# A graph and mixture network on one core: zero products on TensorE, and a norm finished in two batches

## What was changed

- The plan gets a stage "spin" on TensorE: products of a zero tile with a zero tile of 256 columns, added to an unused half of the gate's bank, three to a block for blocks 448 to 452, two for 453 to 465, none for 466 to 477, two again for 478 to 487. Behind the loop, after the graph sum's transposes, come 24 more.
- The opening of the gate's bank becomes a stage of its own, at block 448.
- The second norm's moments are taken in two batches: tiles 0 to 15 at block 414, tiles 16 to 24 at block 449. The norm of the first 16 tiles runs at blocks 417 to 445, two tiles every four blocks; the other 9 follow from block 451, two tiles to a block. Its intermediate lies in another buffer.
- The addition of the second norm's bias ("shift") moves from blocks 416 to 432 to blocks 334 to 350.
- The gate's turn and sum come one block earlier behind its flip (1 and 3 blocks, where it was 2 and 4).

```diff
+NORMED0 = (0, 16, T)
+SPIN = (3, 2, 0, 2)
+SPIN_TAIL = 24
...
     for k in range(5):
-        put("shift", k, pace(MLP, T - 1) - 20 + 4 * k)
-    for i in range(0, T, 2):
-        put("last", i, min(pace(MLP, T - 1) + 15 + i // 2, EBLK))
+        put("shift", k, pace(QUERY, T - 1) + 14 + 4 * k)
+    half = NORMED0[1]
+    for i in range(0, half, 2):
+        put("last", i, pace(MLP, half - 1) + 17 + 2 * i)
+    for i in range(half, T, 2):
+        put("last", i, pace(MLP, T - 1) + 15 + (i - half) // 2)
     for t in range(T):
         slot = pace(MLP, T - 1) + 17 + t * GATE // 2
         put("gate_flip", t, slot)
-        put("gate_turn", t, slot + 2)
-        put("gate_sum", t, slot + 4)
+        put("gate_turn", t, slot + 1)
+        put("gate_sum", t, slot + 3)
     put("blocks_of_kv", 0, pace(KV, T - 1) + 12)
-    for k, slot in ((1, pace(QUERY, T - 1) + 10), (2, pace(MLP, T - 1) + 13)):
+    for k, slot in ((1, pace(QUERY, T - 1) + 10), (2, pace(MLP, half - 1) + 14), (3, pace(MLP, T - 1) + 13)):
         put("moments", k, slot)
         put("moments_root", k, slot)
         put("moments_end", k, slot + 1)
+    put("gate_open", 0, pace(MLP, T - 1) + 12)
+    for j in range(pace(MLP, T - 1) + 12, EBLK):
+        put("spin", SPIN[0] if j < pace(MLP, T - 1) + 17 else SPIN[1] if j < pace(MLP, T - 1) + 30 else SPIN[2] if j < pace(MLP, T - 1) + 18 + T * GATE // 2 else SPIN[3], j)
...
-                        if i == 0:
-                            dve.wait_ge(s_mix2, T)
+                        dve.wait_ge(s_mix2, max(both) + 1)
...
+            def spin(n):
+                for _ in range(n):
+                    pe.matmul(gate[:, C:2 * C], m.zeros[:, 0:P], m.zeros[:, :], start=False, stop=False)
...
+                    elif stage == "gate_open":
+                        pe.wait_ge(s_rec, len(GCOLS))
+                        pe.wait_ge(s_wg, 32)
+                        pe.matmul(gate[:, 0:C], m.zeros[:, 0:P], m.zeros[:, :], start=True, stop=False)
+                        for h in range(CH):
+                            pe.matmul(gate[:, T * X:(T + 1) * X], m.ones[:, :], wg[:, h, :], start=False, stop=False)
+                    elif stage == "spin":
+                        spin(i)
...
                 ins.then_inc(s_flat, 1)
+            spin(SPIN_TAIL)
             pe.wait_ge(s_evac, CH * CHUNKS)
             for t in range(T):
                 pe.wait_ge(s_tanh, t // PART * CH + CH)
```

More of the change, by code:

```diff
@@ L446, in phase_graph0, with part_of @@
         first_pay = [flat[:, s * FPAY:(s + 1) * FPAY] for s in range(4)]
+        def part_of(k):
+            return slice(0, T) if k < 2 else slice(NORMED0[k - 2], NORMED0[k - 1])
         def lane_of(i):
@@ L536, in _, with root @@
             act.dma_start(m.x[0:LAST, T - 1, :], d.x[(T - 1) * P:N, :]).then_inc(s_x[5], 16)
-            def root(k):
+            def root(k, q=slice(0, T)):
                 act.wait_ge(s_var, k + 1)
-                act.activation(m.scratch[:, 3, :], m.scratch[:, 2, :], ACT.Sqrt).then_inc(s_std, 1)
+                act.activation(m.scratch[:, 3, q], m.scratch[:, 2, q], ACT.Sqrt).then_inc(s_std, 1)
             def norm(a, t, out, sem):
@@ L604, in _ @@
                     elif stage == "moments_root":
-                        root(i)
+                        root(i, part_of(i))
                     elif stage == "mlp_norm":
@@ L648, in _ @@
             act.activation(aff[:, 3, :], aff[:, 2, :], ACT.Sqrt)
-            root(3)
+            root(4)
         @block.vector
@@ L761, in build_support, with moments @@
                 ins.then_inc(s_built, 1)
-            def moments():
-                dif, dev, var = (m.scratch[:, i, :] for i in range(3))
-                even, odd = m.stats[:, :, 0:3], m.stats[:, :, 3:6]
+            def moments(q=slice(0, T)):
+                dif, dev, var = (m.scratch[:, i, q] for i in range(3))
+                even, odd = m.stats[:, q, 0:3], m.stats[:, q, 3:6]
                 dve.tensor_tensor(dif, even[:, :, 1], odd[:, :, 1], ALU.subtract)
                 dve.tensor_tensor(dev, even[:, :, 2], odd[:, :, 2], ALU.add)
-                link(dve.tensor_tensor(m.mean[:, :], even[:, :, 1], odd[:, :, 1], ALU.add))
-                dve.tensor_scalar(m.mean[:, :], m.mean[:, :], 0.5, None, ALU.mult)
+                link(dve.tensor_tensor(m.mean[:, q], even[:, :, 1], odd[:, :, 1], ALU.add))
+                dve.tensor_scalar(m.mean[:, q], m.mean[:, q], 0.5, None, ALU.mult)
                 dve.scalar_tensor_tensor(out=var, in0=dif, scalar=0.25, in1=dif, op0=ALU.mult, op1=ALU.mult)
@@ L772, in moments, with moments_end @@
                 dve.tensor_tensor(var, var, dev, ALU.add).then_inc(s_var, 1)
-            def moments_end(k):
+            def moments_end(k, q=slice(0, T)):
                 dve.wait_ge(s_std, k + 1)
-                link(dve.reciprocal(m.rstd[:, :], m.scratch[:, 3, :]))
-                dve.scalar_tensor_tensor(out=nmr[:, :], in0=m.mean[:, :], scalar=-1.0, in1=m.rstd[:, :],
+                link(dve.reciprocal(m.rstd[:, q], m.scratch[:, 3, q]))
+                dve.scalar_tensor_tensor(out=nmr[:, q], in0=m.mean[:, q], scalar=-1.0, in1=m.rstd[:, q],
                                          op0=ALU.mult, op1=ALU.mult).then_inc(s_mom, 1)
@@ L894, in _ @@
                         both = range(i, min(i + 2, T))
-                        if i == 0:
-                            dve.wait_ge(s_mix2, T)
+                        dve.wait_ge(s_mix2, max(both) + 1)
                         for t in both:
                             past(dve, s_x2, t - 1)
-                            dve.scalar_tensor_tensor(out=ta[t % 2][:, :], in0=mix[:, t, :], scalar=m.mean[:, t:t + 1], in1=lnrow[:, 0, :],
+                            dve.scalar_tensor_tensor(out=flat2(tb[t % 2])[:, 0:C], in0=mix[:, t, :], scalar=m.mean[:, t:t + 1], in1=lnrow[:, 0, :],
                                                      op0=ALU.subtract, op1=ALU.mult).then_inc(s_scaled, 1)
@@ L902, in _ @@
                             dve.wait_ge(s_scaled, t + 1)
-                            dve.scalar_tensor_tensor(out=m.x[:, t, :], in0=ta[t % 2][:, :], scalar=m.rstd[:, t:t + 1], in1=m.x[:, t, :],
+                            dve.scalar_tensor_tensor(out=m.x[:, t, :], in0=flat2(tb[t % 2])[:, 0:C], scalar=m.rstd[:, t:t + 1], in1=m.x[:, t, :],
                                                      op0=ALU.mult, op1=ALU.add).then_inc(s_x2, 1)
@@ L906, in _ @@
                         dve.wait_ge(s_stats, 2 * T)
-                        if i == 2:
-                            dve.wait_ge(s_st2, T)
-                        moments()
+                        if i > 1:
+                            dve.wait_ge(s_st2, NORMED0[i - 1])
+                            dve.wait_ge(s_raw, NORMED0[i - 1])
+                        moments(part_of(i))
                     elif stage == "moments_end":
-                        moments_end(i)
+                        moments_end(i, part_of(i))
             dve.wait_ge(s_add, EBLK)
@@ L939, in _ @@
             link(dve.tensor_copy(wsum[:, :], gate[:, T * X:(T + 1) * X]))
-            moments_end(3)
-            dve.wait_ge(s_mom, 4)
+            moments_end(4)
+            dve.wait_ge(s_mom, 5)
             wide = lambda a: a.unsqueeze(2).to_broadcast([P, T, X])
@@ L1068, in _ @@
                         ins.then_inc(s_hid, 1)
-                    elif stage == "gate_flip":
[L1070 to L1075, removed]
+                    elif stage == "gate_open":
[6 more added lines that the diff above has]
+                        spin(i)
+                    elif stage == "gate_flip":
                         pe.wait_ge(s_x2, i + 1)
```

## The computation

```python
def _L0_gnn_ref(input, A, B, edge_row, edge_col, edge_w, bn_weight, bn_bias):
    ...
    vals = support[edge_col] * edge_w[:, None]
    output = jax.ops.segment_sum(vals, edge_row, num_segments=N)
    mean = jnp.mean(output, axis=0)
    var = jnp.mean(jnp.square(output - mean), axis=0)
    normed = (output - mean) * jax.lax.rsqrt(var + BN_EPS) * bn_weight + bn_bias
    return jnp.tanh(normed)
def _L0_mix_ref(x, Wqkv, ln1_g, ln1_b, W1, b1, W2, b2, ln2_g, ln2_b):
    ...
    x1 = layer_norm(t + x, ln1_g, ln1_b)
    h = jax.nn.gelu(jnp.einsum('nfc,oc->nfo', x1, W1) + b1, approximate=False)
    y = jnp.einsum('nfc,oc->nfo', h, W2) + b2
    return layer_norm(y + x1, ln2_g, ln2_b)
def _L0_ffn_ref(x, Wg, bg, W1, b1, W2, b2):
    ...
    gate_scores = jnp.einsum('bsd,ed->bse', x, Wg) + bg
    ...
xn = _layernorm(x, axis=-1)
x = x + _L0_gnn_ref(xn, ...) + _L0_mix_ref(xn[None], ...)[0]
x = x + _L0_ffn_ref(_layernorm(x, axis=-1)[None], ...)[0]
```

## The kernel as it stood

| | |
|---|---|
| median of 3 runs | 1804.88 us (1804.86 to 1807.09) |
| the profiled execution: its time, its span | 1806.48 us, 1804.8 us |
| TensorE matmul, busy | 1533.8 us (85%) |
| VectorE, ScalarE, GpSimd, busy | 1031.8 us (57%), 816.0 us (45%), 742.6 us (41%) |
| mean granted TensorE clock | 0.91 |

### Its profile

One profiled execution on the slowest core, in us unless ns is written; L12 is line 12 of the kernel. 1 busy time (PEld: TensorE's weight loads), 2 busy tenths in 40 slices (PEclk: granted clock), 3 DMA queues, 4 the chain that ended last, 5 costly groups with the idle time before them and its releaser, 6 DMA issues. The chain is left out here.

```text
span 1804.8 us, 28858 instructions
## 1 busy us (share of the span) xinstructions
PE 1533.8 (85%) x8731; PEld 1312.2 (73%) x8732; DVE 1031.8 (57%) x2279; ACT 816.0 (45%) x2466; POOL 742.6 (41%) x853
## 2 busy tenths in 40 slices
PE   3869899967898988776499999999739979994997
PEld 3747567756776876665399999999726669994886
DVE  6888886688887656547433233322258676624332
ACT  3329668845777765240432233222224446671110
POOL 1377766665666777510133333333200072001443
PEclk9979999988999999565599999999969989996999
DMA  5133622352337633313511111111067333233552
GB/s 157 47 102 106 103 86 87 92 79 82 97 91 187 202 103 100 73 22 106 193 35 32 34 36 35 32 34 38 17 191 196 100 80 122 103 118 121 184 174 91
DMA packets 98891, 175.42 MB, mean 97 GB/s; under 512 B 26165, under 2 KB 68100, under 8 KB 98528
## 3 DMA queue, kind: packets, MB, share of 16 engines
q0 software_dynamic: 36944, 105.34, 22.4%
q1 hardware_dynamic: 51994, 58.07, 9.9%
q10 hardware_dynamic: 9846, 10.70, 1.9%
HBM read 137.95 MB, written 38.03 MB: 98 GB/s over the span
## 5 line engine op out<-in xcount | busy, mean ns | idle before, releaser
L527 POOL DMA_INDIRECT g_rows<-support,g_idx x488 | 474.0, 971 | 228.7 <-issue 130.4
L1019 PE MATMUL banks<-g_rows,g_hot 128*128 128x256 f32 x976 | 305.6, 423 | 73.8 <-DVE g_acc L749 41.4
L749 DVE TENSOR_TENSOR g_acc<-g_acc,banks 128x256 f32 x488 | 204.3, 419 | 143.4 <-PE banks L1019 90.0
L1019 PEld LDWEIGHTS banks<-g_rows,g_hot 128*128 128x128 f32 x976 | 183.9, 208 | 137.1 <-issue 87.1
L1303 ACT ACTIVATE ex_hs<-banks,ex_b 128x128 f32<-128x128 f32 x448 | 121.9, 383 | 294.6 <-PE banks L1227 294.6
L1227 PEld LDWEIGHTS banks<-ex_xt,ex_w 128*128 128x128 f32 x1792 | 211.4, 194 | 4.6 <-DVE ex_xt L1316 0.9
L1227 PE MATMUL banks<-ex_xt,ex_w 128*128 128x128 f32 x1792 | 212.0, 277 | 1.2 <-DVE ex_xt L1316 1.2
L1367 PE MATMUL banks<-ffn_w,ex_hs 128*128 x896 | 202.5, 379 | 0.0
L569 ACT ACTIVATE g_hot<-g_hot,g_recw 128x128 f32<-128x128 f32 x488 | 167.0, 391 | 76.7 <-DVE g_hot L743 76.7
L1367 PEld LDWEIGHTS banks<-ffn_w,ex_hs 128*128 128x128 f32 x896 | 166.0, 190 | 20.3
L975 PE MATMUL banks<-ffn_w 128*128 128x272 f32 (+1 forms) x640 | 176.7, 400 | 0.8 <-ACT ffn_w L580 0.8
(11 more groups left out here) (401 smaller groups left out, 2563.4 us busy)
## 6 DMA issues: line engine op xcount, KB each, us to landing
hidden<-ar_ht SPq DMA_DIRECT2D x25, 512.0 KB, 2.8
ffn_w<-in_f_w SPq DMA_DIRECT2D x8, 1024.0 KB, 13.9
ffn_w<-in_f_w ACTq DMA_DIRECT2D x8, 1024.0 KB, 12.0
f_wd<-in_f_wd SPq DMA_DIRECT2D x8, 1024.0 KB, 7.7
g_rows<-support,g_idx POOLq DMA_INDIRECT x488, 2.8
cp_y<-results SPq DMA_DIRECT2D x10, 512.0 KB, 7.4
graph<-cp_gr SPq DMA_DIRECT2D x25, 130.0 KB, 3.1
support<-g_td SPq DMA_DIRECT2D x25, 128.0 KB, 1.7
```

The source lines that it names most:

```text
L527: pool.indirect_dma_start(out=rows[j % RING][:, :], out_offset=None, in_=d.support, in_offset=bass.IndirectOffsetOnAxis(ap=idx[:, j:j + 1] ...
L749: dve.tensor_tensor(a, a, out_bank[j % 6].unsqueeze(1), ALU.add).then_inc(s_add, 1)
L1019: pe.matmul(out_bank[j % 6], hot[j // EB % 3][:, j % EB, :], rows[j % RING][:, :], start=True, stop=True).then_inc(s_sum, 1)
```

## Timing with the edit

The kernel now needs 1.3% less time.

The changed kernel takes 1784.29 us (1774.98 to 1786.82) where the kernel before takes 1805.22 us: a ratio of 0.9874, with a 95% interval of 0.9842 to 0.9906.

A forecast was written before the change was run, and what follows sets the result against it. TensorE at half clock was taken as the bound. Gate stage -20, last loop -10, tail products +2.5, norm +3 gave about -24 us, taken as -21: 1784 us; about 1820 us if zero products do not hold the clock; faster 0.86.

The forecast's parts named there:

- the gate stage ran at half clock: Gate stage beside the MLP: granted clock 0.50 by 740 us, one block 2.80 us, of which 2.18 us products.
- zero products would bring the full clock, and the full clock the gain there: Gate stage: at full clock the products take half the time; about 52 us instead of 72 us, saving some 20 us.
- half of a block's 2.18 us of products: Gate block: its 2.18 us of products at half clock would take 1.09 us at full clock.
- most of the 0.62 us would go with the earlier turn and sum: Gate block: the flip's 0.62 us wait for ScalarE's turn should mostly go, as the round trip loosens.
- the row fetches limit the blocks without zero products, at 1.15 us: Gate stage: the twelve blocks after the first thirteen take about 1.15 us each, limited by the row fetches.
- The whole gate stage was forecast at 52 us: Thirteen blocks of about 1.95 us, twelve of about 1.15 us, ten of 1.3 us: 52 us instead of about 72 us.
- the last loop would be 10 us shorter: Last loop: at full clock its 25 tiles go at VectorE's 0.75 us instead of 1.17 us, 10 us less.
- the 24 products end 2.5 us after the wait they fill: Behind the loop: the 24 tail products need 10.3 us where the wait is 7.8 us, so 2.5 us later.
- the norm beside the MLP costs 3 us: Sixteen norm tiles beside the MLP: most fits on VectorE, 55% busy; with one more square root, 3 us charged.
- the forecast's sum of 24 us: Whole kernel: -20 - 10 + 2.5 + 3, about -24 us.
- the 21 us taken from it: Whole kernel: gain taken as 21 us instead of about 24 us, giving 1784 us.
- an allowance of 3 us for a sagging clock: Gain cut from about 24 to 21 us, as the clock may sag without zero products and in the last loop.

## Looking back

### Why the time was forecast rightly and its cause only in part

The main cause of the measured 21 us is the gate's order on the engines, not the zero products. Before, the flip of a tile on TensorE waited 0.62 us in nearly every block of the gate stage for ScalarE's turn of the tile two before, which in turn had waited for a sum on TensorE in the same block. With the turn and the sum one block closer to the flip, and nothing else changed, the kernel took 1786.57 us (a ratio of 0.9892, 0.9875 to 0.9908); with the whole change but no zero product at all 1782.02 us (0.9872), and with the whole change 1784.29 us (0.9874). The traces show it in the gate stage, from the first flip to the graph sum's transposes: it took 73.7 us before, 53.2 us with the turn and the sum moved alone, and 50.4 us with the whole change, with or without the zero products in the loop. With the zero products alone it took 76.8 us, with the norm in two batches alone 75.5 us. The whole change with turn and sum left where they were was not run.

**That the gate stage ran at half clock: right.** The granted clock was 0.50 from 740 to 790 us before, and a block lasted 2.80 us. But TensorE was not full there: it was busy 7.5 to 8.1 us of 10 us between 740 and 780 us, and the rest was mostly the wait for ScalarE.

**That zero products would bring the full clock, and the full clock the gain there: this step failed.** The forecast counted half of a block's 2.18 us of products as won by them. They do hold the clock: put alone into the kernel before, they kept it at 1.00 until 760 us. But two of them cost 0.87 us in a block and the wait of 0.62 us stayed, so such a block took 2.68 us where one without them took 1.81 us at full and 2.79 us at half clock, and the loop ended 5.6 us later than before. In the other direction, the changed kernel without any zero product kept 1.00 until 750 us in its trace, and its loop ended 24.5 us earlier than before, 3.1 us earlier than with them. Even where the clock did fall, in the kernel with the earlier turn and sum alone, a block without the wait took 2.03 us, and TensorE, with no gap left, was back at full clock before the stage ended. The wait was the thing to remove; in the traces the clock followed. Of the three kernels without the wait and without zero products in the loop, one kept the full clock to the last flip and two won it back within the stage; in the kernel before and with the norm in two batches alone, where the wait stayed, it was 0.50 from 740 to 780 us.

**That most of the 0.62 us would go with the earlier turn and sum: right,** and it should have been given the larger share: no flip waits for ScalarE any more.

**That the row fetches limit the blocks without zero products, at 1.15 us: not in the changed kernel.** There such a block took 1.05 us with TensorE busy 10.00 of 10 us, on rows that had been fetched during the longer blocks ahead. The limit shows where no zero products stand in the loop: one fetch follows another every 1.25 us (0.95 us and 0.30 us of issue), and the last ones took up to 8.4 us to land. That pace is why zero products won nothing in the loop: a full-clock block of 1.05 us is already below it, and a block of 1.91 us lies above. The whole gate stage was forecast at 52 us and took 50.4 us, but it took 50.4 us without any zero product too.

**That the last loop would be 10 us shorter: right in kind.** It was 12.7 us shorter in the trace, VectorE needing 0.66 us a tile and not 0.75 us. Here the zero products are the cause: without the 24 behind the loop the last loop goes at 0.50 from its first tile, and the moments that follow it begin 8.9 us later in the trace. How much of that stays in most executions is less sure: without the 24, the median was 1782.01 us, no longer than with them. Where the zero products in the loop were left out as well, the 24 lowered the median by 5.8 us (1782.02 to 1776.23 us) and the trace by 5.4 us up to these moments. The Trainium skill, Trainium Kernel Development and Optimization, Performance Expectations, calls TensorE's busy time a bad metric of how close a kernel is to roofline; the trace agrees that it misleads, as 820 to 830 us of the kernel before, in its last loop, show TensorE busy 10.00 us of 10 us at a clock of 0.50.

**That the 24 products end 2.5 us after the wait they fill: right,** the gap between transposes and last loop grew by 2.4 us, from 13.5 to 15.9 us.

**That the norm beside the MLP costs 3 us: too much.** Its 16 tiles fitted: the last statistics of the MLP came at 712.51 us instead of 712.00 us, and the first flip 1.8 us later, behind the zero products. Moving the norm wins next to nothing by itself: with it alone, turn and sum where they were and no zero product, the kernel took 1805.45 us (0.9987, 0.9975 to 0.9998). It adds to the earlier turn and sum: in the traces the transposes begin at 777.91 us with turn and sum alone and at 770.32 us with the norm in two batches as well, though the medians (1786.57 and 1782.02 us) differ by less and their intervals overlap.

**Why the number came out.** In the trace the loop gave 21.4 us where 17 us were forecast (20 us for the gate stage, less 3 us for the norm), the last loop 12.7 us where 10 us were, and the total of 31.5 us is above the forecast's sum of 24 us and the 21 us taken from it. The medians lie 10 us nearer to before, since most executions of the changed kernel took 1782 to 1787 us, while all three traced ones took 1774 to 1775 us. The mean granted clock of the four longest (1785 to 1787 us) was 0.930 to 0.931, that of the traced ones 0.935 to 0.937, so these probably lost time at half clock. An execution of 1782.66 us, though, had 0.935, as the traced one of 1775.13 us had, so the clock does not explain all of it. Where the time goes is open: none of the longer ones was traced. A candidate is the last loop, whose clock held for 25 tiles in two traces and for 18 in the third. So the agreement of 1784 us is partly luck: a gain in the loop credited to the wrong cause, and an allowance of 3 us for a sagging clock that stands against an unplaced loss of about 10 us.

**Open, too:** what the zero products in the loop are worth. Without them, and with the 24 behind it, the kernel took 1776.23 us (0.9838, 0.9821 to 0.9854), below the whole change's 0.9874 (0.9842 to 0.9906), but the intervals overlap. In the traces they cost 2 to 5 us of the loop, the last loop then kept its clock for 18 to 25 tiles instead of 11, and on balance the moments behind it begin 1.4 to 3.4 us earlier with them; the medians point the other way.

### What to carry to other kernels

When an engine is slow and also waits in every round, first remove the wait: look for the order in which two engines hand a tile back and forth, and give the hand-over one more block of slack. Zero products can pay where TensorE must wait anyway and work that it limits follows, as ahead of the last loop here; in a stage whose pace another engine set they won nothing. When several parts change at once, run each by itself before one is credited, and compare medians with traces, as a single traced execution may lie at the edge of the spread.

### What the runs showed of the hardware that was not expected

- TensorE's clock can fall while the trace shows no gap in its work: with the 24 products kept and those in the loop left out, the granted clock fell at 793 us, after 11 tiles of the last loop (0.62 us a tile, 1.17 us behind it), in a stretch in which TensorE was busy 10.00 of 10 us. In the changed kernel the same loop kept its clock for all 25 tiles in two traces and for 18 in another.
- The full clock came back within a stage of small products: in the kernel with the earlier turn and sum alone, gapless blocks at 0.50 from 741 us on, then 1.00 at 766 us; with the 24 products behind the loop and none in it, gapless blocks at 0.50 from 732 us on, then 1.00 at 745 us.
- In kernels whose gate stage is the same and has no zero product, the clock was 1.00 in one trace and 0.58 in the other between 730 and 740 us; the loop ended at the same time in both (transposes at 770.32 and 770.31 us), as the fetches, one every 1.25 us in both, set its pace.
